# Two chained convolution blocks with group norm: new program orders on all engines, earlier zero multiplications, and a split first load

### Which function is being tuned?

```python
# x: (32, 128, 14, 14) f32: 4 clips of 8 frames, 128 channels, 196 pixels
def _L0_conv_ref(x, W_weight):            # dynamic 5-tap convolution over time, 4 heads
    w_logits = jnp.einsum('tbc,oc->tbo', xt, W_weight).reshape(T, B, H, K)
    weights = jax.nn.softmax(w_logits, axis=-1)
    xpad = jnp.pad(xt, ((PAD_L, 0), (0, 0), (0, 0)))
    windows = jnp.stack([xpad[k:k + T] for k in range(K)], axis=-1)
    win = windows.reshape(T, B, H, R, K)
    out = jnp.einsum('tbhrk,tbhk->tbhr', win, weights).reshape(T, B, c)
    ...

def _L1_conv_ref(x, weight, bias, delta, coded):   # fake quantisation, then 3x3 convolution
    x_q = _group_fake_quant(x, delta, coded)       # clip(round(x / 2**delta)) * 2**delta
    out = jax.lax.conv_general_dilated(x_q, weight, window_strides=(1, 1), padding=((1, 1), (1, 1)), ...)
    return out + bias[None, :, None, None]

def _gn(v, G=32, eps=1e-05): ...          # group norm without affine, groups of 4 channels

x = x + _L0_conv_ref(_gn(x), L0_conv_W_weight)
x = x + _L1_conv_ref(_gn(x), L1_conv_weight, L1_conv_bias, L1_conv_delta, L1_conv_coded)
```

### What does the change do?

The second half of the first chunk's load moves from SyncE's list to the head of ScalarE's. Three zero multiplications are placed ahead of TensorE's first transpose, and others are placed anew, 51 in place of 64. The lists of TensorE, ScalarE, GpSimd and VectorE hold the same steps in another order, and some steps are split at other frames. No helper function changes. The diff is cut to the loads and to the first part of each list, down to about the first convolutions.

```diff
--- before.py
+++ after.py
@@ -236,7 +236,6 @@
             for c in range(CH):
                 if c == 0:
                     sp.dma_start(images(cols(x_sb, 0, 0, PAIR)), x_d[:, 0:2, :]).then_inc(x_in[0], 16)
-                    sp.dma_start(images(cols(x_sb, 0, 2, PAIR)), x_d[:, 2:4, :]).then_inc(x_in_rest, 16)
                 else:
                     sp.dma_start(images(cols(x_sb, c)), x_d[:, c * HB:(c + 1) * HB, :]).then_inc(x_in[c], 16)
                 if c == 3:
...
@@ -390,145 +389,149 @@
 
 
             pe.wait_ge(warm_ready, 1)
+            keep_warm(3, first_bank)
             tap_weight_transpose()
             keep_warm(6, first_bank)
             moments(0, 0)
             small_transposes()
-            keep_warm(9, first_bank)
+            keep_warm(2, first_bank)
             moments(0, 1)
+            keep_warm(5, first_bank)
+            token_logits(0, 0, 4)
+            keep_warm(2, first_bank)
             weight_transposes(0)
+            moments(0, 2)
             weight_transposes(1)
+            keep_warm(7, first_bank)
+            token_logits(1, 0, 1)
+            weight_transposes(2)
+            token_logits(1, 1, 2)
+            turn_probabilities(0)
+            token_logits(1, 2, 4)
+            keep_warm(2, first_bank)
+            moments(0, 3)
             keep_warm(1, first_bank)
-            token_logits(0, 0, 1)
-            weight_transposes(2)
-            moments(0, 2)
-            token_logits(0, 1, 2)
-            keep_warm(1, first_bank)
-            token_logits(0, 2, 4)
-            keep_warm(1, first_bank)
+            spread_tap(0, 0)
+            spread_tap(0, 1)
+            keep_warm(6, conv_ps[1][:])
+            spread_tap(0, 2)
             count_fitting()
-            keep_warm(10, first_bank)
+            keep_warm(2, conv_ps[1][:])
+            turn_probabilities(1)
+            spread_tap(0, 3)
+            token_logits(2, 0, 2)
+            keep_warm(1, conv_ps[1][:])
+            spread_tap(1, 0)
+            spread_tap(1, 1)
+            keep_warm(2, conv_ps[1][:])
+            moments(0, 4)
+            token_logits(2, 2, 3)
+            spread_tap(1, 2)
+            token_logits(2, 3, 4)
+            keep_warm(3, conv_ps[1][:])
             pe.wait_ge(general_ready, 1)
             is_general = pe.value_load(general[:], min_val=0, max_val=1)
-            turn_probabilities(0)
-            token_logits(1, 0, 1)
-            keep_warm(1, first_bank)
-            token_logits(1, 1, 4)
-            spread_tap(0, 0)
+            spread_tap(1, 3)
+            keep_warm(3, conv_ps[1][:])
+            moments(1, 0)
+            keep_warm(1, conv_ps[1][:])
+            spread_tap(1, 4)
             keep_warm(2, conv_ps[1][:])
-            spread_tap(0, 1)
-            moments(0, 3)
-            keep_warm(4, conv_ps[1][:])
-            spread_tap(0, 2)
-            keep_warm(4, conv_ps[1][:])
-            turn_probabilities(1)
-            token_logits(2, 0, 2)
-            spread_tap(0, 3)
-            token_logits(2, 2, 3)
-            spread_tap(1, 0)
-            keep_warm(1, conv_ps[1][:])
-            token_logits(2, 3, 4)
-            spread_tap(1, 1)
-            keep_warm(2, conv_ps[1][:])
-            spread_tap(1, 2)
-            moments(0, 4)
-            keep_warm(1, conv_ps[1][:])
-            spread_tap(1, 3)
-            keep_warm(5, conv_ps[1][:])
-            spread_tap(1, 4)
-            keep_warm(5, conv_ps[1][:])
-            moments(1, 0)
-            keep_warm(2, conv_ps[1][:])
+            turn_probabilities(2)
             token_logits(3, 0, 4)
-            turn_probabilities(2)
+            spread_tap(2, 0)
             keep_warm(3, conv_ps[1][:])
-            spread_tap(2, 0)
             spread_tap(2, 1)
-            keep_warm(3, conv_ps[1][:])
+            convolve(10)
             spread_tap(2, 2)
-            keep_warm(2, conv_ps[1][:])
+            convolve(3)
+            token_logits(4, 0, 1)
             turn_probabilities(3)
-            token_logits(4, 0, 1)
-            keep_warm(1, conv_ps[1][:])
-            token_logits(4, 1, 2)
+            token_logits(4, 1, 4)
+            moments(1, 1)
+            convolve(1)
             spread_tap(2, 3)
-            token_logits(4, 2, 4)
-            moments(1, 1)
+            convolve(1)
             spread_tap(3, 0)
+            convolve(5)
             spread_tap(3, 1)
-            convolve(13)
+            convolve(12)
             spread_tap(3, 2)
-            convolve(11)
+            convolve(3)
             spread_tap(3, 3)
...
         def _(act):
+            act.dma_start(images(cols(x_sb, 0, 2, PAIR)), x_d[:, 2:4, :]).then_inc(x_in_rest, 16)
             act.dma_start(wd_raw[:], w_dyn).then_inc(wd_in, 16)
             act.dma_start(delta_row[:], delta.rearrange("(o g) -> o g", o=1)).then_inc(delta_in, 16)
             act.dma_start(coded_row[:], coded.rearrange("(o g) -> o g", o=1)).then_inc(coded_in, 16)
@@ -617,111 +620,113 @@
 
 
             squared_means(0, 1)
-            mean_and_bias(0)
-            mean_and_bias(1)
+            squared_means(0, 2)
+            exponentials(0)
             high_weights(0)
-            squared_means(0, 2)
-            high_weights(1)
             normalise(1, 0, 1)
-            high_weights(2)
-            exponentials(0)
             high_parts(0)
             normalise(1, 1, 4)
+            high_weights(1)
+            high_weights(2)
+            mean_and_bias(0)
             take_rows(0)
             squared_means(0, 3)
-            normalise(2, 0, 2)
-            mean_and_bias(2)
+            normalise(2, 0, 1)
             exponentials(1)
+            normalise(2, 1, 2)
             own_tap(0, 0, 3)
             normalise(2, 2, 3)
+            own_tap(0, 3, 4)
             high_parts(1)
-            own_tap(0, 3, 4)
+            normalise(2, 3, 4)
+            normalise(3, 0, 2)
+            take_rows(1)
+            normalise(3, 2, 3)
+            mean_and_bias(1)
+            normalise(3, 3, 4)
             squared_means(0, 4)
-            take_rows(1)
-            normalise(2, 3, 4)
-            normalise(3, 0, 4)
-            normalise(4, 0, 4)
+            normalise(4, 0, 3)
             exponentials(2)
-            own_tap(1, 0, 2)
             squared_means(1, 0)
+            high_parts(2)
+            own_tap(1, 0, 4)
+            take_rows(2)
+            scaled(0, 0, 2)
+            quantise(0, 0)
+            exponentials(3)
+            own_tap(2, 0, 1)
+            scaled(0, 2, 3)
...
@@ -828,79 +833,79 @@
                 pool.tensor_tensor(xs, xs, prod[c % 2][j][:, f * PX:CW], ALU.add).then_inc(added, 1)
 
 
-            step_power()
-            limit_power()
-            fixed_zeros()
             inverse_deviation(0, 0)
             shift(0, 0)
+            step_power()
             inverse_deviation(0, 1)
             shift(0, 1)
+            fixed_zeros()
+            limit_power()
             inverse_deviation(0, 2)
             shift(0, 2)
+            inverse_deviation(0, 3)
+            add_tap(0, 0)
             pool.wait_ge(general_ready, 1)
             is_general = pool.value_load(general[:], min_val=0, max_val=1)
-            inverse_deviation(0, 3)
-            add_tap(0, 0)
             add_tap(0, 2)
             shift(0, 3)
             add_tap(0, 3)
             add_tap(1, 1)
             add_tap(1, 2)
-            inverse_deviation(0, 4)
-            add_tap(1, 3)
-            shift(0, 4)
-            add_tap(1, 4)
             inverse_deviation(1, 0)
             scale(0)
             shift(1, 0)
+            add_tap(1, 3)
+            quantise_general(0, 0)
+            add_tap(1, 4)
+            inverse_deviation(0, 4)
+            shift(0, 4)
             add_tap(2, 0)
+            quantise_general(0, 1)
             add_tap(2, 2)
-            quantise_general(0, 0)
             add_tap(2, 3)
-            quantise_general(0, 1)
             inverse_deviation(1, 1)
             scale(1)
...
@@ -1112,206 +1117,207 @@
                                          ALU.subtract).then_inc(wlo_ready, 1)
 
 
+            averaging_matrix()
             warm_zeros()
-            averaging_matrix()
             tap_weights()
+            selection()
             statistics(0, 0, 0)
             statistics(0, 0, 1)
             expanded_rows()
-            selection()
             squared_means(0, 0)
             statistics(0, 1, 0)
             statistics(0, 1, 1)
             negative_mean(0, 0)
+            negative_square(0, 0)
+            deviation_squares(0, 0)
+            variance(0, 0)
             statistics(0, 2, 0)
+            statistics(0, 2, 1)
+            statistics(0, 3, 0)
+            normalise(0, 0, 1)
+            negative_mean(0, 1)
+            normalise(0, 1, 3)
             small_columns()
-            negative_square(0, 0)
-            statistics(0, 2, 1)
-            deviation_squares(0, 0)
-            statistics(0, 3, 0)
-            variance(0, 0)
```

(306 more changed lines are left out.)

45 lines of the change are left out of this document (6 added, 39 removed).

### What does the profiler show before the change?

How to read it: one execution, slowest core, us unless ns; L and a number is a source line. 1 busy time by engine, 2 the same in 40 slices (tenths; PEclk the granted TensorE clock), 3 DMA queues, 4 the chain that set the end, 5 groups by cost and what they waited for, 6 DMA issues and landing times.

```text
span 108.0 us, 1956 instructions
## 1 busy us (share of the span) xinstructions
PE 98.7 (91%) x617; PEld 85.1 (79%) x617; DVE 81.7 (76%) x229; ACT 58.4 (54%) x153; POOL 61.4 (57%) x80
## 2 busy tenths in 40 slices
PE   0959997999999889999999999999999999999970
PEld 0243872858647359999999999999999999999960
DVE  1489799988997799986898998688649999522220
ACT  1301353897876969999882049487036228246000
POOL 6106610619999968799935969980871990040000
PEclk9999999999999999999999999999999999999999
DMA  2899920000000000002022021110220050222222
GB/s 63 219 340 373 334 82 3 0 0 0 6 0 3 0 0 9 0 0 74 6 74 74 0 80 35 39 65 13 80 74 0 0 157 1 77 81 74 74 74 74
DMA packets 8785, 7.19 MB, mean 67 GB/s; under 512 B 431, under 2 KB 8644, under 8 KB 8772
## 3 DMA queue, kind: packets, MB, share of 16 engines
q1 hardware_dynamic: 8736, 7.01, 20.8%
q10 hardware_dynamic: 36, 0.01, 0.0%
HBM read 3.81 MB, written 3.21 MB: 65 GB/s over the span
## 4 chain that ended last, share of the span: by engine, by line
PE 67%; DVE 12%; POOL 11%; DMA 3%; issue 2%; ACT 1%; SPq 0%; DVEq 0%; POOLq 0%; ACTq 0%
PE conv_ps L350 46%; POOL x_sb L828 10%; PE tap_ps L340 7%; DVE st L964 5%; PE front_ps L309 5%; PE tap_ps L356 4%; DMA x_sb<-in_x_dram 3%; PE turn_ps L322 2%; PE turn_ps L291 2%; POOL rstd L780 2%; DVE w_lo L1110 2%; PE conv_ps L275 1%; DVE sel L929 1%; ACT w_hi L570 1%; DVE prod L1062 1%
## 5 line engine op out<-in xcount | busy, mean ns | idle before, releaser
L350 PE MATMUL conv_ps<-q,w_lo 128*128 128x364 f32 (+1 forms) x144 | 48.5, 337 | 0.0
L350 PE MATMUL conv_ps<-q,w_hi 128*128 128x364 f32 (+1 forms) x144 | 48.2, 335 | 0.0
L828 POOL TENSOR_TENSOR x_sb<-x_sb,prod 128x784 f32<-128x784 f32 (+3 forms) x26 | 38.5, 1484 | 12.0 <-DVE x_sb L1062 7.0
L350 PEld LDWEIGHTS conv_ps<-q,w_hi 128*128 128x128 f32 x144 | 27.2, 189 | 0.2 <-issue 0.2
L350 PEld LDWEIGHTS conv_ps<-q,w_lo 128*128 128x128 f32 x144 | 27.3, 189 | 0.0
L595 ACT ACTIVATE u_int<-x_sb,sh,scl 128x196 int32<-128x196 f32 x32 | 16.4, 556 | 14.4 <-POOL sh L797 14.4
L1062 DVE TENSOR_TENSOR prod<-g_sb,tap_ps 128x784 f32<-128x784 f32 (+3 forms) x28 | 21.9, 786 | 2.8 <-PE tap_ps L340 2.0
L780 POOL TENSOR_TENSOR rstd<-ve,neg_half 128x4 f32<-128x4 f32 (+1 forms) x13 | 15.1, 1162 | 14.1 <-DVE ve L1000 14.1
L964 DVE BATCH_NORM_STATS2 st<-x_sb 128x6 f32<-128x392 f32 x32 | 17.6, 566 | 2.4 <-DMA x_sb<-in_x_dram 1.9
L1082 DVE SCALAR_TENSOR_TENSOR x_sb<-conv_ps,bias_mean,x_sb 128x196 f32<-128x196 f32 x32 | 11.9, 412 | 9.4 <-PE conv_ps L350 9.4
L340 PE MATMUL tap_ps<-rows,sel 128*128 128x392 f32 (+1 forms) x64 | 17.8, 357 | 0.4 <-DVE prod L1062 0.4
(11 more groups left out here) (72 smaller groups left out, 78.3 us busy)
## 6 DMA issues: line engine op xcount, KB each, us to landing
out_dram<-x_sb SPq DMA_DIRECT2D x16, 196.0 KB, 2.6
x_sb<-in_x_dram SPq DMA_DIRECT2D x7, 392.0 KB, 8.1
wc_raw<-in_L_conv_weight_dram SPq DMA_DIRECT2D x1, 576.0 KB, 7.5
x_sb<-in_x_dram SPq DMA_DIRECT2D x2, 196.0 KB, 3.1
wd_raw<-in_L_conv_W_weight_dram ACTq DMA_DIRECT2D x1, 10.0 KB
delta_row<-in_L_conv_delta_dram ACTq DMA_DIRECT2D x1, 0.0 KB
coded_row<-in_L_conv_coded_dram ACTq DMA_DIRECT2D x1, 0.0 KB
small_rows<-in_L_conv_bias_dram ACTq DMA_DIRECT2D x1, 0.5 KB
```

Source lines behind the costliest of these rows:

```text
L350: return pe.matmul(o, weights[:, dy * KS + dx, :], q[:, pair, r0 + dy - 1:r1 + dy - 1, c0 + 2 * (dx - 1):c1 + 2 * (dx - 1)], **flags)
L828: pool.tensor_tensor(xs, xs, prod[c % 2][j][:, f * PX:CW], ALU.add).then_inc(added, 1)
```

### How long did it take before?

| | |
|---|---|
| median time (3 runs) | 109.83 us |
| time of the profiled execution | 109.71 us |
| its span | 108.0 us |
| PE busy | 98.7 us (91%) |
| DVE busy | 81.7 us (76%) |
| POOL busy | 61.4 us (57%) |
| ACT busy | 58.4 us (54%) |
| granted TensorE clock | full in all slices |
| zero multiplications (`warm`) | 20.35 us of PE busy, all before 42.2 us |

### Faster or slower?

The edit saved 4.3% of the run time.

The changed kernel took 104.34 us (median of 4 runs, 104.25 to 104.63) against 109.32 us for the kernel before (4 runs, 108.51 to 112.15): a ratio of 0.957, 95% interval 0.949 to 0.965; the ratio leaves out the execution of 112.15 us, which is 3% above the fastest. The medians differ by 5.0 us, where the prediction had 3.3 us less.

The account below looks back on a forecast made before the run. TensorE, gapless from the first convolution, was taken to bound the kernel: start at 35.5 us plus 68.5 gives 104.0, plus 0.8 us of new gaps and 1.7 us between span and time: 106.5 us, range 104.5 to 109.2 us.

Parts of the forecast that it names:

- TensorE runs without a gap, so the start sets the end: TensorE from first to last convolution: 62.4 us of real work, no gap; the convolutions' start and TensorE's feeding set the end.
- The power waits for its turn, worth 4.4 us: GpSimd before the first quantised pair: variance there at 33.6 us, power taken at 37.9 us; moving it ahead saves about 4.4 us.
- The front 2 us or a little more shorter, so a start at 35 to 36 us: Steps up to the first product: it comes 2 us or more earlier; together the first convolution comes 6 to 7 us earlier.
- 2.7 us of work moves behind the start: TensorE's list: six tap multiplications, chunk 4's logits, a transpose and a moment follow the first convolution, leaving TensorE 65.1 us.
- 0.8 us of new gaps: TensorE's convolution stretch: 0.8 us of waits, as VectorE and GpSimd, nearly full from 40 to 50 us, must deliver chunks 1 to 3 earlier.
- the case for 110.5 us: GpSimd and VectorE can't follow: TensorE waits about 4 us after the first 36 convolutions, and later chunks wait again.
- The rival that the shorter front alone is the cause: Rival set for the experiments: with the power put back behind the adds, the time would still be 104.3 to 105.3 us.

### Why the direction was right and the gain too small

The kernel took 104.34 us in place of 109.32 us, ratio 0.957. I had said 106.5 us with a range from 104.5 us, so the median lies 0.16 us below the range as written; applied to the 109.83 us that I started from, the ratio gives 105.1 us, inside it.

**Main cause.** TensorE is busy without a gap from its first convolution to its last, before and after, so the end moves with that start and with the work left behind it. The first convolution moved from 42.23 to 33.65 us, 8.6 us earlier, and the work behind it grew from 62.4 to 65.5 us: 5.5 us off the span, 5.0 us off the median. That start came earlier mainly because GpSimd takes the power for the first quantised pair as soon as its variance is there, and no longer behind two adds and another power. With only this stretch of GpSimd's list put back, the changed kernel took 111.08 us, against 109.22 us for the kernel before: without this place nothing of the gain is left, since TensorE's new list stands there for 4.8 us with nothing else to do. The place is needed but not shown to be enough, as it was not moved alone.

**"TensorE runs without a gap, so the start sets the end": right, with one limit.** The start and the work behind it predict the span as long as TensorE keeps its clock. With the power put back, TensorE idled 4.8 us, its granted clock went from full to half, and the same 65.5 us of work took 68.3 us.

**The power waits for its turn, worth 4.4 us: right.** It waited 4.35 us before and 0.08 us after. With only the lists behind chunk 0 in the new order, which takes this wait away too, the kernel took 106.64 us, about half of the gain.

**The front 2 us or a little more shorter, so a start at 35 to 36 us: the step that missed most.** The start was 33.65 us. The first product came 2.6 us earlier, and the variance that feeds the first quantised pair 3.5 us earlier. I read the lead at the first product and carried it on, where I should have followed the lists to the variance: behind the product, rows of chunk 1, products and statistics also changed places. The kernel with the new lists only behind chunk 0 separates this. Its first product came at 20.7 us in place of 21.8 us, although its lists are the old ones up to there, and its variance at 31.6 us in place of 33.6 us. So 0.9 us of the 3.5 us come from the orders behind the product. Up to 1.1 us is a difference between executions: the profiled one of the kernel before took 109.71 us, where seven and nine later executions had medians of 109.22 and 108.62 us. The new front lists themselves gave 1.5 us against the one execution and 2.6 us against the other, about what I had said. ScalarE's order, where a copy of chunk 3's rows no longer stands between scalings, gave 0.7 us more. These 0.9 and 0.7 us are what the sum did not hold.

**2.7 us of work moves behind the start: nearly right,** 3.1 us measured.

**0.8 us of new gaps: wrong, there were none.** VectorE was busy 9.87 us of 10 between 50 and 60 us and still delivered in time. Nor did TensorE wait 4 us behind the first 36 convolutions, as in the case for 110.5 us. The three steps make up the difference of the spans: 1.85 us from the start, 0.8 us from the gaps, less 0.4 us of moved work.

**What the sum did not hold: TensorE's pace in the front.** I counted the zero multiplications as filler. The old lists with 13 zeros fewer took 114.02 us, against 109.22 us: their 512-column multiplications took 591 to 634 ns up to 28 us of the span and 379 ns behind that, and the first convolution came 4.4 us later. The change leaves out 13 too and doesn't pay this. The zeros and the weight transposes of the kernel before (first two rows) and of the changed kernel (count; shortest, median and longest ns; first and last start us):

```profile
L356 PE MATMUL tap_ps<-warm x9: 608/634/635, 7.6 to 11.0; 128*128 128x512 bf16 x9
L275 PE MATMUL conv_ps<-ident,wc_raw x8: 324/421/454, 11.7 to 13.2; 128*128 128x128 f32 x8
```

```profile
L355 PE MATMUL tap_ps<-warm x5: 376/378/379, 8.8 to 9.7; 128*128 128x512 bf16 x5
L274 PE MATMUL conv_ps<-ident,wc_raw x8: 272/278/339, 12.2 to 13.2; 128*128 128x128 f32 x8
```

So the full pace was there at 8.8 us after the change, at about 13 us before it, and at 28 us with the 13 zeros fewer. It differs between executions too: with the same front lists as before, the kernel that is new only behind chunk 0 had a median of 278 ns for these transposes from 10.8 us. Which of the placements brings the pace was not found, as even without the first three zeros one profiled execution was at full pace at 8.7 us. What the earlier pace is worth in the changed kernel was not separated from its orders.

The Trainium skill (TensorE: Matmul & The Clock Gate, What's actually happening) says that "the default state is throttled, and activity releases the throttle"; the durations of both traces agree. The Trainium skill (TensorE: Matmul & The Clock Gate, Wait — 56ns, not 53.3ns?) gives 426.7 and 215.7 ns from start to start for 512 columns at the two levels; nine zeros in 4.02 us before the change and five in 1.24 us after it agree with that, once a last one's own duration of 634 or 378 ns is taken off: 0.42 and 0.22 us.

**The other named parts.** With the load of the first chunk's second half put back on SyncE the kernel took 104.19 us, so the split brought nothing. Without the three first zeros two of six times were 104.05 and 104.20 us, and four were 107.2 to 107.9 us, while none of the nine executions with them, four of the changed kernel and five with the load put back, was above 105.6 us. The orders without these zeros can reach the gain; whether the zeros keep the other executions short stays open, as no profile shows the four.

**The rival that the shorter front alone is the cause fell.** The kernel with the power put back keeps the new front and loses the whole gain. With the new lists only down to the end of chunk 0's products, the kernel took 110.88 us, slower than before: ScalarE stood 3.0 us at a step that waits for the last chunk's statistics, ahead of rows that were ready, and TensorE's granted clock fell to half for 3 us. How much of that loss is the order and how much the clock was not separated, and a front joined to the old lists in another way could do better.

### What carries over to other kernels?

Where one engine is full to the end, find the step that lets it begin its full stretch, follow that step's inputs back, and ask of each whether it waits for data or for its turn in a list; here it was one 1.0 us GpSimd step that stood behind 5.3 us of others. Don't value a shorter front by itself: check the next entries of every list for a step that waits for something that hasn't moved. And before leaving out filler on TensorE, read the durations of equal multiplications over time, not only the granted clock.

### What did the runs show of the hardware that was not expected?

- A granted clock of 1.00 from the start of the span doesn't show full pace: with fewer zeros, fourteen zero multiplications had a median of 634 ns up to 18.7 us under a clock row of 1.00, and 27 later ones 379 ns.
- The granted clock also fell where the longest idle piece just ahead was 0.86 us. With the split taken back, TensorE was busy 0.89, 0.25 and 1.00 us of the three microseconds from 20 us, and the clock was 0.50 from 23 us, back at 1.00 by 27 us; other executions of that kernel had 0.999 to 1.0 and were 1.2 to 1.5 us faster. The changed kernel's profiled execution was busy 1.00, 0.13 and 1.00 us in the same three microseconds and kept a clock of 1.00, so this gap alone doesn't decide it.
- The tap weights landed at 4.2 us in place of 2.5 us when ScalarE issued a load of x ahead of theirs, and VectorE's first statistics began at 5.5 us in place of 3.4 us, yet the changed kernel had its first variance 1.7 us earlier than before (8.48 against 10.14 us). The load is not the only cause of the late statistics: with it put back they still began at 5.3 us, as TensorE's transpose of the tap weights, which VectorE copies first, stood behind the three early zeros until 4.2 us.
